# A two-layer graph attention on eight cores: one block for both paths, bank 0 kept free, and the last stages in another order

## What was changed

Both paths now stand in one block. The general path's loads and its store move from SyncE to ScalarE, each engine waits for a new semaphore, decided, before it loads the verdict, and SyncE ends with the wait for the two stores. The verdict (decide) is formed between finish(0) and finish(1). The sums of the two smallest groups are placed in banks 3, 4 and 5, so that bank 0 is free once group 7 is read. Units 2, 3, 0, 1, 4 of group 6's second-layer products have places in late slots (before: 2, 3, 4, 5, 6), and each takes its part of earlier_sums with it. odd_entries goes from behind the last job to the factors of group 7. The copy of the column sums and mean_rows go behind the flags. The high part of the last chunk is computed by VectorE, and the scale and quotients of the two smallest groups take fewer instructions. Three of the stage tables and the places of checks, compares and early compares have other numbers.

```diff
--- before.py
+++ after.py
@@ -47,23 +47,23 @@
 
 SUMS, SCALE, VALUE, EXPS, X1, SQUARE, VAR, NORM, TURN, RECT, MULT, COPY, COLS, FACT, GF, HI, LO = range(17)
 USUAL = (3, 6, 9, 12, 15, 18, 21, 21, 21, 21, 23, 24, 26, 27, 30, 30, 33)
-SIXTH = (5, 6, 6, 6, 7, 9, 9, 12, 12, 12, 13, 14, 15, 15, 17, 18, 19)
-CLOSE = (4, 4, 4, 4, 6, 7, 8, 9, 9, 9, 9, 10, 11, 12, 13, 13, 15)
-EIGHTH = (4, 4, 4, 5, 6, 6, 8, 9, 10, 10, 11, 12, 13, 13, 16, 17, 17)
+SIXTH = (3, 6, 7, 7, 8, 10, 11, 12, 12, 12, 14, 16, 17, 18, 19, 21, 23)
+CLOSE = (3, 4, 4, 4, 6, 7, 8, 9, 9, 10, 10, 10, 13, 13, 13, 13, 15)
+EIGHTH = (4, 5, 5, 5, 6, 6, 8, 8, 9, 9, 10, 10, 12, 12, 15, 16, 16)
 STAGES = (USUAL,) * 6 + (SIXTH, CLOSE, EIGHTH)
 
 
 
 PARTS = tuple((b // 8, b, 4) for b in range(0, 56, 4)) + ((7, 56, 4), (8, 60, 2), (9, 62, 2))
-COMPARES = tuple((16 * q + 16 + a, 0) for q in range(6) for a in (9, 11)) + ((118, 2), (120, 0), (124, 2))
+COMPARES = tuple((16 * q + 16 + a, 0) for q in range(6) for a in (9, 11)) + ((119, 0), (120, 0), (124, 2))
 MASKS = tuple((16 * q + 16 + a, 2) for q in range(6) for a in (10, 12)) + ((120, 2), (121, 1), (127, 2))
 UNITS_AT = tuple(16 * q + 16 + 13 for q in range(6))
-UNITS_LATE = {121: 2, 122: 3, 125: 4, 126: 5, 127: 6}
-
-CHECKS = ((119, 1), (121, 0), (122, 0), (122, 2), (123, 1), (125, 2), (126, 1), (129, 2))
+UNITS_LATE = {121: 2, 122: 3, 123: 0, 124: 1, 126: 4}
+
+CHECKS = ((119, 1), (120, 0), (122, 0), (122, 1), (124, 0), (125, 2), (126, 0), (129, 2))
 
 LAST_SROW = 57
-AHEAD_AT = (61, 62, 63, 73, 76, 91, 93, 108, 112)
+AHEAD_AT = (59, 62, 64, 70, 77, 90, 97, 109, 113)
 K_SROW, K_SROW_COPY = 5, 6
 LAG = 4
 
@@ -75,11 +75,14 @@
         ident = ctx.enter_context(nc.sbuf_tensor("ident", [P, P], F32))
         wblk = ctx.enter_context(nc.sbuf_tensor("wblk", [2 * F, 2, 2 * (F + 2)], F32))
         stored = nc.alloc_semaphore("stored")
-        fast(nc, x, adj, w, out, fast_int, ident, wblk, stored)
-        general(nc, x, adj, out, fast_int, ident, wblk, stored)
-
-
-def fast(nc, x, adj, w, out, fast_int, ident, wblk, stored):
+        decided = nc.alloc_semaphore("decided")
+
+        block = ctx.enter_context(nc.Block())
+        fast(nc, block, x, adj, w, out, fast_int, ident, wblk, stored, decided)
+        general(nc, block, x, adj, out, fast_int, ident, wblk, stored, decided)
+
+
+def fast(nc, block, x, adj, w, out, fast_int, ident, wblk, stored, decided):
     _, JB, F = x.shape
     N, E, F2 = JB * P, F + 1, 2 * F
     C2, EW = 2 * E, F + 2
@@ -260,8 +263,6 @@
         flags_ready = sem("flags_ready")
         counted = sem("counted")
 
-        block = ctx.enter_context(nc.Block())
-
         def u32(t):
             return t.bitcast(U32)
 
@@ -363,12 +364,29 @@
         def wide(t, n):
             return t.unsqueeze(2).broadcast_to([P, t.shape[1], n])
 
+        def place_of(g, k):
+
+
+            free = 3 * banks_of[SMALL]
+            if g <= SMALL:
+                return k
+            return free + k if g == SMALL + 1 else free + 6 + k if k < 3 else free + 4
+
         def bank_of(g, k):
-
-            return (k // 3 + sum(banks_of[SMALL:g])) % BANKS
+            return place_of(g, k) // 3
 
         def chunk(g, k):
-            return acc[:, bank_of(g, k), k % 3 * C2:(k % 3 + 1) * C2]
+            at = place_of(g, k) % 3
+            return acc[:, bank_of(g, k), at * C2:(at + 1) * C2]
+
+        def is_first(g, k):
+
+            return all(bank_of(g, n) != bank_of(g, k) for n in range(k))
+
+        def chunks_in(g, j):
+
+            banks = [bank_of(g, k) for k in range(2 * GROUPS[g][1])]
+            return [k for k, b in enumerate(banks) if b == sorted(set(banks), key=banks.index)[j]]
 
         def pairs_of(t):
             return t.unsqueeze(3).broadcast_to([P, t.shape[1], 2, E])
@@ -419,6 +437,7 @@
                 n = slice(h * HB, (h + 1) * HB)
                 sp.wait_ge(out_ready, h + 1)
                 sp.dma_start(out[:, n], ex[:, n]).then_inc(stored, 16)
+            sp.wait_ge(stored, 32)
 
         @block.gpsimd
         def _(pool):
@@ -718,7 +737,6 @@
             copy_wh(MB + q)
             factors(MB + q)
             second_compare(len(PARTS) - 1, (0,))
-            high_part(MB + q)
             span_exps(1)
             for h in range(2):
                 scale_others(h)
@@ -825,15 +843,18 @@
                     for n in range(near_blocks):
                         for c, tile in enumerate(masks):
                             k = 2 * b + c
-                            first = l == 0 and n == 0 and k % 3 == 0
+                            first = l == 0 and n == 0 and is_first(g, k)
                             if first and g > 0:
 
-                                before = min(g - 1, SMALL - 1) if bank_of(g, k) or g <= SMALL else SMALL
-                                pe.wait_ge(sums_read, first_bank[before] + bank_of(g, k) + 1)
+                                before = min(g - 1, SMALL - 1)
+                                if g > SMALL + 1 and k == 3:
+                                    pe.wait_ge(sums_read, first_bank[g])
+                                else:
+                                    pe.wait_ge(sums_read, first_bank[before] + bank_of(g, k) + 1)
                             r = nc.tensor.matmul(chunk(g, k), tile[:, n, b * P:(b + 1) * P].bitcast(FP8),
                                                  G0[:, near_blocks * l + n, c].rearrange("p t e -> p (t e)"), start=first,
                                                  stop=False, skip_group_check=True)
-                            if l == jobs_of[g] - 1 and n == near_blocks - 1 and k % 3 == 2:
+                            if l == jobs_of[g] - 1 and n == near_blocks - 1 and place_of(g, k) % 3 == 2:
                                 r.then_inc(banks_done, 1)
                 if blocks[-1] == GROUPS[g][1] - 1:
                     r.then_inc(jobs_done, 1)
@@ -883,10 +904,10 @@
                                 if p == len(PARTS) - 1 and n == blocks - 1 and (k % 3 == 2 or k == 2 * NB - 1):
                                     m.then_inc(last_banks, 1)
 
-            def earlier_sums():
+            def earlier_sums(units):
 
                 pe.wait_ge(addedL, UNITS)
-                for u in range(NB):
+                for u in units:
                     for c in range(2):
                         nc.tensor.matmul(chunk(0, 2 * u + c), ident[:], sumsL[:, u, c].rearrange("p t e -> p (t e)"),
                                          start=False, stop=False, skip_group_check=True)
@@ -931,18 +952,23 @@
                 stages(s, 2)
                 if s in UNITS_LATE:
                     last_products(ENDS, (UNITS_LATE[s],))
+                    earlier_sums((UNITS_LATE[s],))
             half_products(JOBS - 1, 0)
             half_products(JOBS - 1, 1)
             for s in BEHIND:
                 for third in range(3):
                     stages(s, third)
             q = NG - 1
-            last_products(ENDS, (7, 0, 1))
-            last_products(q - 2, range(HB))
+            left = [u for u in range(6) if u not in UNITS_LATE.values()]
+            last_products(ENDS, left)
+            earlier_sums(left)
+            last_products(q - 2, range(6))
+
+            last_products(ENDS, (6, 7))
             turn(MB + q)
             multiply(MB + q)
-            last_products(q - 2, range(HB, NB))
-            earlier_sums()
+            earlier_sums((6, 7))
+            last_products(q - 2, (6, 7))
             last_products(q - 1)
             sum_nodes(1)
             last_products(q)
@@ -1056,6 +1082,10 @@
                 dve.wait_ge(wh_copied, copies(m + 1))
                 if m >= 1:
                     dve.wait_ge(hi_ready, m)
+                if m == LAST_CHUNK:
+
+                    tts(table(m)[:, :, :, 0], whc[:, n, 0:E].unsqueeze(2).broadcast_to([P, size(m), 2, E]),
+                        pairs_of(fcol[:, n]), ALU.mult).then_inc(hi_ready, 1)
                 tts(gf[:, n], whc[:, n, 0:E].unsqueeze(2).broadcast_to([P, size(m), 2, E]), pairs_of(fcol[:, n]),
                     ALU.mult).then_inc(gf_ready, 1)
 
@@ -1150,14 +1180,15 @@
 
                 dve.wait_ge(lo_ready, MB + q)
                 by_chunk = R[:].rearrange("p n c e -> p (n c) e")
-                chunks = 2 * GROUPS[q][1]
                 for j in range(banks_of[q]):
                     if j < banks_of[q] - 1:
                         dve.wait_ge(banks_done, first_bank[q] - q + j + 1)
                     else:
                         dve.wait_ge(jobs_done, first_job[q + 1])
-                    n = min(3, chunks - 3 * j)
-                    nc.vector.tensor_reduce(by_chunk[:, 3 * j:3 * j + n], acc[:, bank_of(q, 3 * j), 0:n * C2]
+                    ks = chunks_in(q, j)
+                    at = place_of(q, ks[0]) % 3
+                    nc.vector.tensor_reduce(by_chunk[:, ks[0]:ks[-1] + 1],
+                                            acc[:, bank_of(q, ks[0]), at * C2:(at + len(ks)) * C2]
```

(53 more changed lines are left out.)

## The computation

```python
def reference(x, adj, L0_gnn_W, L0_gnn_a, L1_gnn_W, L1_gnn_a):   # x 8192x64 f32, adj 8192x8192 int32
    def gat(h, W, a):                       # layer 1 uses W.T
        Wh = h @ W
        e = leaky_relu((Wh @ a[:64])[:, None] + (Wh @ a[64:])[None, :], 0.2)
        attention = softmax(where(adj > 0, e, -9e15), axis=1)
        return elu(attention @ Wh)
    x = x + gat(relu(layernorm(x)), L0_gnn_W, L0_gnn_a)
    x = x + gat(relu(layernorm(x)), L1_gnn_W, L1_gnn_a)
    return x
```

## Baseline

| | |
|---|---|
| time, median of 3 (lowest to highest) | 856.23 us (855.19 to 858.83) |
| profiled execution: its time, the span of its slowest core | 856.38 us, 854.6 us |
| busy: TensorE matmul, VectorE, ScalarE, GpSimd | 76%, 80%, 84%, 12% |
| DMA engines, mean busy share in the slices of the first 811 us | 0.9 or more |
| TensorE's wait for the last small sums (`acc` L880 behind `R` L1160) | 1.2 us |
| VectorE's wait for the column sums (`csum` L1084 behind `S` L813) | 2.0 us |
| ScalarE, one check of a whole tile (L621) | 3.7 us |
| store of half of the output, from issue to landing | 1.7 us |

### Profiler output for the unedited kernel

One profiled execution on the slowest core, in us unless ns is written; L12 is line 12 of the kernel. 1 busy time (PEld: TensorE's weight loads), 2 busy tenths in 40 slices (PEclk: granted clock), 3 DMA queues, 4 the chain that ended last, 5 costly groups with the idle time before them and its releaser, 6 DMA issues. The chain is left out here.

```text
span 854.6 us, 22056 instructions; the slowest of 8 cores (849.9 to 854.6 us)
## 1 busy us (share of the span) xinstructions
PE 646.3 (76%) x9606; PEld 628.4 (74%) x9606; DVE 682.3 (80%) x932; ACT 722.0 (84%) x851; POOL 100.4 (12%) x158
## 2 busy tenths in 40 slices
PE   1578887794988589794977749885887759687983
PEld 0478877794988589794977749885887749687983
DVE  3589879968898789868789668987789687889785
ACT  0499999779787989789997999889998799699862
POOL 4331000100101000110001001010000101020110
PEclk9999999988999799988989979998999989898997
DMA  9999999998999999999999999999999999999800
GB/s 148 86 86 86 86 86 87 87 87 73 81 86 87 86 86 87 87 87 84 87 85 87 88 86 81 86 87 87 86 87 86 87 84 87 86 86 87 73 3 14
DMA packets 19251, 71.02 MB, mean 83 GB/s; under 512 B 2128, under 2 KB 2512, under 8 KB 19024
## 3 DMA queue, kind: packets, MB, share of 16 engines
q0 software_dynamic: 18432, 67.12, 94.1%
q1 hardware_dynamic: 576, 2.36, 0.9%
q10 hardware_dynamic: 144, 0.10, 0.0%
HBM read 270.63 MB, written 0.26 MB: 317 GB/s over the span
## 5 line engine op out<-in xcount | busy, mean ns | idle before, releaser
L833 PE MATMUL acc<-G,a 128*128 128x130 f16 x7904 | 533.5, 228 | 102.2 <-DVE a L1110 97.8
L833 PEld LDWEIGHTS acc<-G,a 128*128 128x128 fp8e4 x7904 | 510.8, 102 | 112.1 <-DVE a L1110 99.3
L574 ACT ACTIVATE a<-srow,bigd 128x1024 uint8<-128x1024 f32 x448 | 475.7, 1142 | 28.1 <-PE acc L833 28.1
L1102 DVE TENSOR_TENSOR a<-ring,a 128x1024 uint32<-128x1024 uint32 x98 | 119.6, 1221 | 91.1 <-ACT a L574 82.6
L442 POOL DMA_DIRECT2D ring<-adj x105 | 56.2, 536 | 609.1 <-DVE a L1110 601.9
L1092 DVE TENSOR_TENSOR entries<-entries,ring 128x1024 uint32<-128x1024 uint32 x99 | 120.5, 1217 | 0.0
L1110 DVE TENSOR_TENSOR a<-ring,a 128x1024 uint32<-128x1024 uint32 x98 | 119.2, 1216 | 0.0
L855 PE MATMUL S<-late 128*128 128x130 f16 x384 | 51.5, 223 | 24.7 <-issue 24.7
L609 ACT ACTIVATE late<-srow,bigd 128x1024 uint8<-128x1024 f32 x56 | 59.6, 1140 | 0.0
L855 PEld LDWEIGHTS S<-late 128*128 128x128 fp8e4 x384 | 38.3, 100 | 25.8 <-issue 25.8
L855 PE MATMUL S<-late,kept 128*128 128x130 f16 x384 | 51.8, 225 | 0.0
(11 more groups left out here) (173 smaller groups left out, 623.8 us busy)
## 6 DMA issues: line engine op xcount, KB each, us to landing
ring<-adj POOLq DMA_DIRECT2D x105, 512.0 KB, 22.1
kept<-adj POOLq DMA_DIRECT2D x18, 512.0 KB, 53.2
late<-adj POOLq DMA_DIRECT2D x5, 512.0 KB, 91.8
xs<-x SPq DMA_DIRECT2D x1, 1792.0 KB, 15.2
xs<-x SPq DMA_DIRECT2D x1, 256.0 KB, 3.4
out<-ex SPq DMA_DIRECT2D x2, 128.0 KB, 1.7
wp<-weights ACTq DMA_DIRECT2D x1, 98.0 KB, 3.6
```

The costliest lines, as they stand in the source:

```text
L574: r = nc.scalar.activation(to[:, b], srow_of(0, g)[:, 0:rows], ACT.Relu, bias=bigd[0][:, blocks * l + b:blocks * l + b + 1], scale=BIG)
L833: r = nc.tensor.matmul(chunk(g, k), tile[:, n, b * P:(b + 1) * P].bitcast(FP8), G0[:, near_blocks * l + n, c].rearrange("p t e -> p (t e)" ...
L1102: tts(u32(to), u32(tile), u32(to), ALU.bitwise_and).then_inc(a1_ready, 1)
```

## Forecast, written ahead of the run

From 824.99 us a chain of waits was taken to bound the kernel: TensorE to the column sums, then VectorE to the last store. Gains of 2.5, 0.7 and 2 us made 5.2 us, hence 851.0 us, range 846.5 to 855.5.

## On the chip

The kernel now needs 0.5% less time.

The kernel after takes 852.67 us against 857.11 us before (medians of 20 runs each), a ratio of 0.995 (95% interval 0.994 to 0.996), 4.4 us less. The profiled execution of after took 850.76 us, the lowest of its 20, so its span is compared with before's only in stretches that repeat on every core.

A forecast was written before the change was run, and what follows sets the result against it.

The forecast's parts named there:

- The check of all entries (2.1 us on VectorE) leaves the chain: Behind the last job: 1.23 us of odd and some 0.8 beside it move into slots where VectorE has gaps.
- TensorE's tail shortened by bank 0 and by ten of the sixteen earlier sums: Tail: bank 0 spares TensorE a 1.2 us wait, ten products 2.3 us; 2.5 us counted together with the check.
- The forecast's caution: On the check and the earlier sums' products: both shorten parallel chains, so they don't add in full.
- The checks of the ranges: Far entries, judge and flags run in the 2.0 us wait for the column sums, which leaves 0.7 us.
- ScalarE's scaling: In the first half: it becomes the limit once the checks run in the wait, leaving a 0.7 us gain.
- The two terms together: 2.5 us for the check and TensorE's shorter tail, plus 0.7 us for far entries, judge and flags.
- One block gives 2 us: Span's end: every engine can skip the general path while the store is on its way, 2 us.
- the verdict's place: Between the halves: it moves 0.6 us of VectorE's work and doesn't move the second store.
- Half of the 4 us behind the store's landing goes: Behind the last store's landing: of some 4 us of drain, block ends and skipped path, perhaps half goes, 2 us.
- Stalls in the slots, the other side: Slots: new order stalls TensorE or ScalarE twice for 3.7 us, near 861 us; slower by over 0.5% had chance 0.09.

## Afterwards

### Why the prediction was right in its time and wrong in half of its reasons

The main cause of the measured 4.4 us: VectorE no longer waits for TensorE's column sums behind the last job (2.0 us before, none after), and the span no longer goes on for 4.0 us behind the landed store while the engines skip the general path (0.4 us after on the slowest core), since the verdict is formed some 4 us ahead of the last output instruction's end. The first gave 2.3 us together with slightly shorter steps, the second 1.6 us net, as the last store now lands later; 0.5 us stay unassigned. The forecast was 851.0 us, a gain of 5.2 us; the time was 852.67, a gain of 4.4.

- **The check of all entries (2.1 us on VectorE) leaves the chain: wrong.** The chain of waits before the change showed it, but other work was just as long: without the check VectorE idles 1.59 us until TensorE has made the last small sums, and ScalarE has a 3.8 us check and 2.2 us of compares queued ahead of the exponential that follows. With the check of all entries alone put back behind the last job, the last output instruction stayed at 26.82 us after the last whole-tile XOR. Beside the other edits it is worth nothing; on the kernel before it was not moved alone.
- **TensorE's tail shortened by bank 0 and by ten of the sixteen earlier sums, 2.5 us with the check: right in place and nearly in size.** Putting back TensorE's order, the bank and VectorE's order together cost 2.2 us, 1.1 of it by bank 0 with TensorE's late units and last order. The forecast's caution, that such gains don't add since the chains run in parallel, was the right one, but it was not carried far enough: with the earlier sums alone put back (2.3 us later column sums) the cost was nothing.
- **The checks of the ranges run in the wait for the column sums, 0.7 us: mis-told.** The forecast added this to TensorE's gain, but both remove the same 2.0 us wait. With the sums behind the last job, the new order is worth 1.1 us; the sums in the slots make the wait vanish too. ScalarE's scaling, which the forecast named as what would then limit the first half, doesn't limit it. The two terms together were put at 3.2 us and gave 2.3, the larger part of the overestimate.
- **One block gives 2 us: the sum was near (1.6), the cause was wrong.** One block alone on the kernel before gave a ratio of 0.9991 (0.997 to 1.0011) and 0.1 us in the trace. I had taken the verdict's place for 0.6 us of VectorE's work that moves nothing. It does not move the store, but it starts the way of the other engines past the general path. With the verdict late and one block, the end took 5.7 us again in place of 4.1, of which SyncE waited 3.7 us behind the landed store for TensorE's sequencer.
- **Half of the 4 us behind the store's landing goes: two misses that partly cancelled.** On the slowest core of before the last store left at 848.9, landed 1.7 us later and the span ended 4.0 us behind that. After, it left at 844.7, took 3.9 us, and the span ended 0.4 us behind. So 3.6 us went and 2.2 came back as a slower store: its last nine packets start only when a 16 KB transfer of instructions has ended, within 0.03 us, on all five cores of after where it took 3.7 us or more (2.2 to 2.5 us on the other three).
- **Stalls in the slots, the other side: did not show.** With the old places in the slots the ratio was 0.9963 (0.995 to 0.9976), against 0.995 (0.994 to 0.996) with the new ones.

Two pages of the Trainium skill bear on the end. "Runtime: NRT & Kernel Launch", section Instruction fetch mechanics, says that a taken branch to a target outside the window that is loaded forces a fetch by DMA before the engine goes on. The traces agree in kind: in the 3.7 us of waiting for the engines that branch over the general path, five transfers of instructions start on the core looked at. The Trainium skill's page "DMA: Bandwidth & Descriptors", section Anatomy of one DMA — SWDGE (gpsimd) path, puts about 2 us on the setup and completion of one transfer issued from GpSimd; the undisturbed stores here, issued by SyncE, took 1.7 us from issue to landing. The same page, section Queues, rings and completion order, says that a semaphore increment of a DMA lands only behind every earlier write of that engine, across its queues. That would let fetched instructions delay a store's landing even when its data are through. Here more than the increment is late: the nine packets themselves, eight of 1 KB and one of 4 bytes, start only when the instruction packet has ended. The records don't name the DMA engine of a packet, so that they shared one is inferred from these times.

### What to carry to other kernels

Before summing gains behind the last job, ask for each edit which parallel chain ends next: here a wait for TensorE and ScalarE's queued work, level with VectorE's within 0.1 us, hid all of a 2.1 us saving, and three edits shared one 2.0 us wait. A path that is skipped at run time costs its skip at the end, so form the verdict as early as the data permit, and look at block and verdict together: one block with a late verdict moved the end by 0.1 us. Then look at what the skip's own transfers collide with, here the last store. Counting from an event that all cores share tells 0.1 us effects where the whole time scatters by several us.

### What the runs showed of the hardware

- The way past the skipped path took longer than a store: with the verdict at the last output instruction, SyncE waited 3.7 us more behind the landed store, in both kernels with one block that had it so.
- A store of 128 KB took 1.7 or 1.8 us to land on every core in all kernels with the late verdict, and 2.0 to 4.1 us for the last one in the kernels with the early verdict (2.2 to 4.0 us over the eight cores of after). Not its closeness to the first store (4.1 us apart: still 2.9 to 3.9 us) and not VectorE's skip (left out: still up to 4.0 us) makes it. On every core where it took 3.1 us or more, the last nine of its 144 packets started within 0.03 us of the end of a 16 KB packet of a queue named instruction. Which engine's instructions these are was not seen.
